# Eight-core transformer stack on Trainium2: one barrier fewer a section, keep-warm matmuls behind sections, and cross attentions that compute values by feature

## The chip, the cores and the metric

The kernel runs on the eight cores of one Trainium2 chip. Cores 2b and 2b+1 hold sequence b of four, so each core has 512 tokens, as two chunks of 256. The metric is the device time of the slowest core, in microseconds (us). Before the change three runs had a median of 1055.88 us (1055.14 to 1060.96).

## The reference, cut to what matters

`x` has shape (4, 512, 256), the context `ctx_768` (4, 64, 192). Each of the four layers adds a cross attention and a feed-forward network to `x`, both on a layer norm without gain or bias.

```python
x = x + _L0_xattn_ref(_layernorm(x), ctx_768, ...)   # 16 heads of 64, no bias but b_out
x = x + _L0_ffn_ref(_layernorm(x), ...)              # mixture of three low-rank experts, 1024 hidden
x = x + _L1_xattn_ref(_layernorm(x), ctx_768, ...)   # 8 heads of 32, biases
x = x + _L1_ffn_ref(_layernorm(x), ...)              # ternary weights, 8-bit activations, conv
x = x + _L2_xattn_ref(_layernorm(x), ctx_768, ...)   # 16 heads of 16, output through a 2-layer net
x = x + _L2_ffn_ref(_layernorm(x), ...)              # six layers of local attention and gated net
x = x + _L3_xattn_ref(_layernorm(x), ctx_768, ...)   # 16 heads of 16
x = x + _L3_ffn_ref(_layernorm(x), ...)              # a shared expert and two of eight routed ones
# a cross attention, here L1's
q, k, v = x @ Wq.T + bq, y @ Wk.T + bk, y @ Wv.T + bv      # then split into heads
attn = softmax(einsum('bhqd,bhkd->bhqk', q, k) / sqrt(D_HEAD))
out = einsum('bhqk,bhkd->bhqd', attn, v)
return out.transpose(0, 2, 1, 3).reshape(b, s, 256) @ Wo.T + bo
```

## The kernel before, in words

The program is a row of nine sections, in this order: start (constants), l0x, l0f, l1x, l1f, l2x, l2f, l3x, l3f, and a store. The letter x stands for a cross attention, f for a feed-forward part. Each section is a block with one program per engine: TensorE (PE), VectorE (DVE), ScalarE (ACT), GpSimd (POOL) and SyncE (SP), which issues most loads. A section's work is a list `order` written out by hand; each engine walks the list and does what concerns it, with semaphores between engines. So the place of an entry in the list is its place in every engine's queue. When a section's block ends, all engines meet at the block's exit; then POOL clears the section's semaphores (line 96), and all engines meet again (`all_engine_barrier`, line 97).

`x` stays in SBUF, transposed, 256 features as two tiles of 128 partitions. Every section starts with a layer norm (lines 109 to 158): PE multiplies with a matrix that gives the mean (131), DVE subtracts it (143), ACT squares (152), PE gives the variance (137), ACT takes its logarithm and an exponential of minus half of that (156, 158), and DVE scales (148). `keep_warm` (103) puts matmuls of zeros into PE's queue. `split_matmul` (37 to 43) makes an fp32 product of three passes, from a rounded high part and a bf16 rest.

`cross_attention` (418 to 915) serves l0x, l1x, l2x and l3x. SPLIT is true for l0x alone, whose 1024 attention features are more than the 256 of `x`. A section runs a lead for chunk 0, then `heads(b)` and `tail(b)` for both chunks (l3x for one). The lead holds the norm, the keys (`key`: PE at 591, DVE spreads the keys of each head into its own block with one operation a head, 784 and 786), the values (`val_in`: 600, ACT copies into `vblk` at 870) and the queries (625). The rooms `vblk`, `mT` and `negpair` are cleared at the head of DVE's program (767 to 773). In a chunk's scores PE makes rough scores by token (`chunk`, 641), DVE takes the maximum of each head (801), PE turns it (`maxturn`, 668) and then for each pair of heads makes exact scores (655) less the maximum (660); ACT exponentiates (885). `value` (679) takes the exponentials as weights and a pair's values and ones columns as moving data, so the outcome has tokens in its partitions; DVE takes the reciprocal (811) and multiplies (818). `turn` (691) transposes back to features, ACT copies with the value bias (876). Then come `out` (707), or `up` and `down` (719, 727), and `update` (826).

In l0x, DVE and ACT split the normalised tokens of a chunk (`xn_low` at 841, `xn_high` at 900) and the query weights (838, 897). POOL splits `wo` (567, 569) and then the weights of l0f (237, 239). Section l0f (`mole`, 2690 to 2960) runs both chunks; DVE also prepares l1f's weights there, in pieces: sums (282), scales (301), clamps (308), each a 128x512 operation.

Of the kernel before, what the change touches and what calls it, by code (L numbers as in the profile page):

```python
# [7 lines left out]
F32R = mybir.dt.float32r  # L8
# [14 lines left out]
CK = ((0, 128), (1, 64))  # L23
EPS = 1e-5
# [51 lines left out]
class Section:  # L76

    def __init__(self, nc, ctx, name, signals=None):
        self.nc, self.ctx, self.name = nc, ctx, name
        self.signals = signals or ctx  # L80
        self.numbers = []
# [9 lines left out]
    def block(self):  # L91
        def clear():
# [68 lines left out]
class CrossWeights:  # L161


    def __init__(self, nc, ctx, signals, name, A, w, scale_in=None):
# [9 lines left out]
        self.bq, self.bk, self.bv = (s.sb(n, [P, NC]) if self.biased else None for n in ("bq", "bk", "bv"))  # L174
# [5 lines left out]
        self.n_vectors = 16 * (1 + 3 * self.biased + self.ffn + (scale_in is not None))  # L180
# [8 lines left out]
    def load_others(self, sp):  # L189
        w = self.w  # L190
        for k, rows in CK:
            sp.dma_start(self.wv[0:rows, k, :], w["wv"][k * P:k * P + rows, :]).then_inc(self.wv_loaded.sem, 16)
        vectors = [(self.bo, w["bo"])]
        if self.biased:
            vectors += [(self.bq, w["bq"]), (self.bk, w["bk"]), (self.bv, w["bv"])]
# [222 lines left out]
def cross_attention(nc, K, name, H, hd, W, scale=1.0, chunks=tuple(range(B)), ahead=(), split=None):  # L418
# [27 lines left out]
    with ExitStack() as ctx:  # L446
# [4 lines left out]
        b1, bq, bk, bv, bo, qscale = W.b1, W.bq, W.bk, W.bv, W.bo, W.qscale  # L451
# [8 lines left out]
        rec = s.sb("recip", [P, 2, NT, 2])  # L460
        otok = s.sb("out_by_token", [P, NT, A])
# [15 lines left out]
        ctx_loaded, vclear = K.ctx_loaded, s.sig("vblk_cleared")  # L477
# [6 lines left out]
        o_ready, rec_ready, o_norm = s.sig("out_ready", NP), s.sig("recip_ready", NP), s.sig("out_normed", NP)  # L484
# [75 lines left out]
        if SPLIT or split is not None:  # L560
            @block.gpsimd
            def _(pool):
# [7 lines left out]
                if split is not None:  # L570

                    split.split(pool)

        @block.tensor
        def _(pe):
# [118 lines left out]
            def out(b, c):  # L694
# [5 lines left out]
                pe.wait_ge(ot_taken.sem, ot_taken.at(b, c + 1))  # L700
# [31 lines left out]
            for what, b, *at in pe_lead + order:  # L732
# [29 lines left out]
                elif what == "down":  # L762
                    down(b, *at)

        @block.vector
        def _(dve):
            dve.memset(vblk[:, :, :], 0.0)
            dve.memset(mT[:, :], 0.0)
            dve.memset(negpair[:, :, :], 0.0).then_inc(vclear.sem, 1)
            dve.wait_ge(vclear.sem, 1)  # L770
            dve.tensor_copy(negpair[0:16, :, :], K.negident[:, :].rearrange("h (j e) -> h j e", e=1).broadcast_to([16, 16, KEYS]))
            dve.memset(vblk[0:KEYS, :, hd:hd + 1], 1.0)
            dve.memset(vblk[KEYS:P, :, OW - 1:OW], 1.0).then_inc(vclear.sem, 1)

            def key(n):
                dve.wait_ge(k_ready.sem, n + 1)
                if n == 0:
                    dve.wait_ge(vec_loaded.sem, W.n_vectors)
                for i in range(KC):
                    c = n * KC + i  # L780
                    keys = ps[:, KEY_BANKS[n], i * KEYS:(i + 1) * KEYS]
                    for j in range(nh):
                        if biased:
                            ins = dve.tensor_scalar(kblk[:, c, j, :], keys, bk[:, c:c + 1], K.rows(hd, j), ALU.add, ALU.mult)
                        else:
                            ins = dve.tensor_scalar(kblk[:, c, j, :], keys, K.rows(hd, j), None, ALU.mult)
# [11 lines left out]
            def chunk(b, n):  # L798
# [3 lines left out]
                                  AX.X, ALU.max).then_inc(s_max.sem, 1)  # L802

# [25 lines left out]

            for what, b, *at in dve_lead + order:  # L830
# [2353 lines left out]
```

## Time and profile before

| | us |
|---|---|
| median of three runs | 1055.88 |
| the profiled execution | 1058.82 |
| its span, core 5, the slowest | 1057.0 |
| spans of the other cores | 1043.7 to 1054.5 |
| PE busy in the span | 977.2 (92%) |
| DVE, ACT, POOL busy | 611.6, 492.0, 427.6 |
| l0x, l0f, l1x, l2x: 6 to 97, 99 to 158, 158 to 196, 244 to 303 | PE busy 81.8, 47.8, 34.6, 54.0 |
| l2f: 303 to 990 | PE busy 657 |
| l3x, l3f: 990 to 1021, 1021 to 1054 | PE busy 27.4, 27.7 |

The page gives busy time and its share of the span for each engine; the granted clock of TensorE is given for windows of the span, 1.00 being full speed (2.4 GHz) and 0.50 half (1.2 GHz). A timeline row has a start, a duration, the engine, the line of the kernel, the operation, what it writes and reads, a count where equal neighbours were put together, and in brackets the idle time ahead of it with what ended it.

### The profile page before, as it was taken

How to read it: one execution, taken by the hardware profiler on the slowest of the kernel's cores; microseconds unless marked ns; L12 is line 12 of the kernel's file. 1: busy time of each engine (PE TensorE's matmuls, PEld its weight loads, DVE VectorE, ACT ScalarE, POOL GpSimd, SP SyncE). 2: the span in 40 equal slices, each digit the busy share in tenths (PEclk: the TensorE clock that was granted, in tenths of full speed). 3: DMA queues.
4: the chain of work that ended last, by engine and by line, in shares of the span. 5: the costliest groups of instructions: out<-in, count | busy, mean ns of one | idle time of the engine just before them, and what ended most of it. 6: DMA issues, size and time to landing. Idle time of an engine off the chain costs nothing. (4 is left out here: it accounts for less than half of the span.)

```text
span 1057.0 us, 22694 instructions; the slowest of 8 cores (1043.7 to 1057.0 us)
## 1 busy us (share of the span) xinstructions
PE 977.2 (92%) x9129; PEld 675.5 (64%) x9129; DVE 611.6 (58%) x1422; ACT 492.0 (47%) x1039; POOL 427.6 (40%) x404
## 2 busy tenths in 40 slices
PE   8799879898989999999999999999998999899887
PEld 4476656534755777676757677775867676656555
DVE  4443674576336575757576576747664767553632
ACT  2233212342235565647564575646564765453132
POOL 0800230206506555619371566528372853460000
PEclk8899988999889999999999999999999999899799
DMA  8201500004012232222422333122513341333000
GB/s 215 75 2 50 175 1 1 1 1 121 22 40 51 72 94 81 71 65 51 130 60 47 77 98 118 31 66 57 145 41 88 81 129 51 85 79 88 1 1 11
DMA packets 57444, 70.66 MB, mean 67 GB/s; under 512 B 19136, under 2 KB 39548, under 8 KB 57084
## 3 DMA queue, kind: packets, MB, share of 16 engines
q1 hardware_dynamic: 57340, 69.21, 24.2%
q8 instruction: 73, 1.20, 0.5%
q14 instruction: 31, 0.25, 0.1%
HBM read 58.28 MB, written 0.26 MB: 55 GB/s over the span
## 5 line engine op out<-in xcount | busy, mean ns | idle before, releaser
L41 PE MATMUL l2f_ps<-l2f_in_wqkv,l2f_xs 128*128 128x512 f32 x272 | 153.8, 565 | 0.5 <-DVE l2f_sin_part L2308 0.4
L2501 POOL TENSOR_TENSOR l2f_w_low<-l2f_in_weight_slots,l2f_w 128x512 bf16<-128x512 f32 (+4 forms) x84 | 66.9, 807 | 161.0 <-ACT l2f_w L2592 160.8
L2488 POOL TENSOR_TENSOR l2f_by_token<-l2f_by_token,l2f_sin_part 128x512 f32<-128x512 f32 x90 | 114.8, 1283 | 28.2 <-DVE l2f_sin_part L2308 28.1
L2501 POOL TENSOR_TENSOR l2f_in_wqkv_low<-l2f_in_weight_slots,l2f_in_wqkv 128x512 bf16<-128x512 f32 x60 | 76.5, 1288 | 90.6 <-ACT l2f_in_wqkv L2592 90.3
L42 PE MATMUL l2f_ps<-l2f_in_wqkv_low,l2f_xs 128*128 128x512 bf16 x272 | 106.3, 391 | 0.0
L43 PE MATMUL l2f_ps<-l2f_in_wqkv,l2f_xs_low 128*128 128x512 bf16 x272 | 105.7, 389 | 0.0
L42 PE MATMUL l2f_ps<-l2f_lows,l2f_w 128*128 128x256 bf16 (+10 forms) x374 | 100.3, 270 | 0.0
L2496 POOL TENSOR_TENSOR l2f_by_token<-l2f_by_token,l2f_rnorm 128x512 f32<-128x512 f32 x90 | 92.5, 1044 | 8.3 <-ACT l2f_rnorm L2550 7.2
L2157 PE MATMUL l2f_ps<-l2f_qT,l2f_wo 128*128 128x256 f32 (+1 forms) x384 | 87.2, 378 | 3.7 <-ACT l2f_qT L2587 2.1
L2304 DVE TENSOR_TENSOR l2f_by_token<-l2f_ps,l2f_in_rotary 128x512 f32<-128x512 f32 x90 | 61.6, 684 | 46.7 <-ACT l2f_qk_squares L2534 45.9
L41 PE MATMUL l2f_ps<-l2f_xn_high,l2f_w 128*128 128x256 f32 (+7 forms) x242 | 80.3, 350 | 0.4 <-DVE l2f_lows L2370 0.4
L2157 PEld LDWEIGHTS l2f_ps<-l2f_qT,l2f_wo 128*128 128x128 f32 x384 | 70.5, 202 | 14.0 <-ACT l2f_qT L2587 2.8
L2534 ACT ACTIVATE l2f_qk_squares<-l2f_ps 128x512 f32<-128x512 f32 x90 | 53.6, 595 | 51.6 <-PE l2f_ps L43 48.2
L2320 DVE TENSOR_REDUCE l2f_max_by_token<-l2f_ps 128x4 f32<-128x512 f32 (+1 forms) x96 | 57.4, 639 | 27.6 <-PE l2f_ps L2059 27.6
L2379 DVE SCALAR_TENSOR_TENSOR l2f_ps<-l2f_ps,l2f_b,l2f_gate 128x256 f32<-128x256 f32 (+7 forms) x66 | 30.0, 455 | 69.9 <-ACT l2f_gate L2613 69.7
L41 PEld LDWEIGHTS l2f_ps<-l2f_in_wqkv,l2f_xs 128*128 128x128 f32 x272 | 51.6, 190 | 28.3 <-issue 3.6
L42 PEld LDWEIGHTS l2f_ps<-l2f_in_wqkv_low,l2f_xs 128*128 128x128 bf16 x272 | 26.4, 97 | 65.4 <-issue 62.3
L43 PE MATMUL l2f_ps<-l2f_xn_high,l2f_w_low 128*128 128x256 bf16 (+7 forms) x242 | 63.4, 263 | 0.0
L2327 DVE RECIPROCAL l2f_recip<-l2f_ps 128x4 f32<-128x4 f32 (+1 forms) x96 | 16.8, 175 | 79.0 <-PE l2f_ps L2127 79.0
L2308 DVE TENSOR_TENSOR l2f_sin_part<-l2f_ps,l2f_in_rotary 128x512 f32<-128x512 f32 x90 | 61.1, 679 | 0.0
L2309 DVE TENSOR_REDUCE l2f_sumsq<-l2f_qk_squares 128x8 f32<-128x512 f32 x90 | 60.7, 674 | 0.0
L2024 PE MATMUL l2f_ps<-ident,l2f_by_token 128*128 128x128 f32 x360 | 54.4, 276 | 4.3 <-POOL l2f_by_token L2496 2.8
(488 smaller groups left out, 2283.6 us busy)
## 6 DMA issues: line engine op xcount, KB each, us to landing
l2f_in_weight_slots<-in_L_ffn_Wqkv SPq DMA_DIRECT2D x72, 256.0 KB, 3.3
l2f_v_by_window<-l2f_v_by_window SPq DMA_DIRECT2D x40, 260.0 KB, 3.9
l2f_in_weight_slots<-in_L_ffn_W SPq DMA_DIRECT2D x36, 256.0 KB, 2.9
l2f_wo<-in_L_ffn_Wo SPq DMA_DIRECT2D x6, 1024.0 KB, 6.1
l2f_in_rotary<-in_rotary SPq DMA_DIRECT2D x6, 512.0 KB, 5.5
l0f_in_w<-in_L_ffn_W SPq DMA_DIRECT2D x2, 1024.0 KB, 11.9
l1f_in_weights<-in_L_ffn_w SPq DMA_DIRECT2D x2, 1024.0 KB, 9.2
l0x_in_wq<-in_L_xattn_w_q SPq DMA_DIRECT2D x1, 1024.0 KB, 8.9
```

The source lines that it names most:

```text
L41: pe.matmul(out, weights[0].bitcast(F32R), moving[0].bitcast(F32R), start=start, stop=False)
L42: pe.matmul(out, upper(weights[0]), moving[1], start=False, stop=False)
L43: return pe.matmul(out, weights[1], upper(moving[0]), start=False, stop=stop)
L2024: ins = pe.transpose(ps[:, bank, c * P:(c + 1) * P], qk_tok[:, t % 2, u * BANK + c * P:u * BANK + (c + 1) * P], K.ident[:, :])
L2157: ins = pe.matmul(ps[:, Y_BANK, m * T + first:(m + 1) * T], wo[:, p, m * P:(m + 1) * P], qT[:, p, first:T], start=p == 0 and m == 0, stop= ...
L2304: dve.tensor_tensor(to, part, cos, ALU.mult)
L2308: dve.tensor_tensor(sn, swapped, sin, ALU.mult).then_inc(qk_taken.sem, 1)
L2309: dve.tensor_reduce(ss[:, t, u, :], sq[:, n % 2, :].rearrange("p (h d) -> p h d", d=hd), AX.X, ALU.add).then_inc(sum_ready.sem, 1)
L2320: dve.tensor_reduce(top, tiles, AX.X, ALU.max).then_inc(rough_maxed.sem, 1)
L2488: pool.tensor_tensor(part, part, tsn[:, n % 2, :], ALU.add).then_inc(rope_ready.sem, 1)
L2496: pool.tensor_tensor(view, view, r, ALU.mult).then_inc(tok_ready.sem, 1)
L2501: pool.tensor_tensor(low, raw, w, ALU.subtract).then_inc(done.sem, 1)
```

## The change

Section ends: line 97's barrier goes; a section's semaphores are released one section later. WARM_END puts keep-warm matmuls at the end of seven sections, and l0f and l3f get more of them inside.

Small cross attentions (l1x, l2x, l3x): the value bias is loaded as one more row of `wv`, against a row of ones in the context. `value` takes the values, and a block of ones, as weights and the exponentials (128x256) as moving data, so the outcome has features in its partitions, and beside it the denominators; a group of GP head pairs (two in l1x, four in l2x and l3x) fills 128 partitions. Then ACT takes Ln and Exp of the denominators and DVE multiplies once per group. The transposes and their copies go. The keys of several heads are spread by one DVE operation. The rooms are cleared behind the centring and behind the scaling.

In l0x the lead has another order, the keys are spread by two operations, and POOL waits with l0f's weights for chunk 1's split tokens. The clamps of l1f's weights move from l0f's DVE program to l1x's.

```diff
-WARM = {"start": 10, "l0f": (4, 6, 7), "l1f": (4, 3, 3, 4, 6, 4, 4), "l3f": (5, 6, 8), "l0x": (2, 4, 3, 6, 4, 5, 15), "l1x": (3, 2, 2, 3, 3, 3), "l2f": (10, 6, 13), "l2x": (3, 2, 2, 3, 3, 3), "l3x": (3, 2, 2, 3, 3, 3)}
+WARM = {"start": 10, "l0f": (4, 6, 7, 5, 4, 2), "l1f": (4, 3, 3, 4, 6, 4, 4), "l3f": (7, 8, 17), "l0x": (2, 4, 3, 6, 4, 5, 15), "l1x": (3, 2, 2, 3, 3, 3),
+        "l2f": (10, 6, 13), "l2x": (3, 2, 2, 3, 3, 3), "l3x": (3, 2, 2, 3, 3, 3)}
+WARM_END = {"l0x": 4, "l0f": 4, "l1x": 4, "l1f": 12, "l2x": 4, "l2f": 8, "l3x": 4}
...
+        self.retired = None if signals else ExitStack()
+        self.signals = signals or self.retired
...
-            self.nc.all_engine_barrier()
+            release_signals()
+            RETIRED.append(self.retired)
 
         self.ctx.callback(clear)
         return self.ctx.enter_context(self.nc.Block())
+
+
+RETIRED = []
+
+
+def release_signals():
+
+    while RETIRED:
+        RETIRED.pop().close()
...
+        if self.biased:
+            for c in range(self.A // P):
+                sp.dma_start(self.wv[ONE_ROW:ONE_ROW + 1, 1, c * P:(c + 1) * P], w["bv"][:, c:c + 1].rearrange("p a -> a p"), allow_slow_non_contiguous=True)\
+                    .then_inc(self.wv_loaded.sem, 16)
...
-            pe_lead = [("mean", 0), ("warm", 0, FREE_BANK, WARM[name][6]), ("key", 0, 0), ("var", 0), ("key", 0, 1), ("val_in", 0)]
-            dve_lead = [("mean", 0), ("query_weights", 0, 0), ("scale", 0), ("query_weights", 0, 1), ("split", 0), ("key", 0, 0), ("key", 0, 1)]
-            act_lead = [("mean", 0), ("query_weights", 0, 0), ("query_weights", 0, 1), ("var", 0), ("split", 0), ("val_in", 0)]
+            pe_lead = [("mean", 0), ("warm", 0, FREE_BANK, WARM[name][6]), ("var", 0), ("key", 0, 0), ("key", 0, 1)]
+            dve_lead = [("mean", 0), ("scale", 0), ("split", 0), ("query_weights", 0, 0), ("query_weights", 0, 1), ("key", 0, 0), ("key", 0, 1)]
+            act_lead = [("mean", 0), ("var", 0), ("split", 0), ("query_weights", 0, 0), ("query_weights", 0, 1)]
         else:
             pe_lead = dve_lead = act_lead = [("mean", 0), ("key", 0, 0), ("var", 0), ("val_in", 0), ("scale", 0)]
         lead = [("warm", 0, FREE_BANK, W_XN)]
-        lead += [("query", 0, c) for c in range(NC)] + [("mean", 1)] * (B > 1)
+        lead += [("query", 0, c) for c in range(NC)] + [("mean", 1)] * (B > 1) + [("val_in", 0)] * SPLIT
...
+                    if SPLIT:
+                        pool.wait_ge(xn_split.sem, xn_split.at(1, 1))
...
-                    for k, rows in CK:
+                    for k, rows in ((0, P), (1, ONE_ROW + biased)):
...
+                if not SPLIT:
+                    c, rows = j // GP, slice(j % GP * 2 * hd, (j % GP + 1) * 2 * hd)
+                    pe.matmul(ps[rows, c, 0:T], vblk[:, j, :], prob[:, j % 4, :], start=True, stop=True)
+                    pe.matmul(ps[rows, c, T:2 * T], own[:, :], prob[:, j % 4, :], start=True, stop=True).then_inc(o_ready.sem, 1)
+                    return
...
+                    pe.wait_ge(o_norm.sem, o_norm.at(b, NC))
+                    if b + 1 < B:
+                        pe.wait_ge(q_taken.sem, q_taken.at(b + 1, NC))
...
+            keep_warm(K, pe, ps[:, QUERY_BANK, :], WARM_END[name])
...
+            def value_room():
+                dve.memset(vblk[:, :, :], 0.0).then_inc(cleared.sem, 1)
+                if SPLIT:
+                    dve.wait_ge(cleared.sem, 1)
+                    dve.memset(vblk[0:KEYS, :, hd:hd + 1], 1.0)
+                    dve.memset(vblk[KEYS:P, :, OW - 1:OW], 1.0).then_inc(cleared.sem, 1)
+                else:
+                    dve.memset(own[:, :], 0.0).then_inc(cleared.sem, 1)
+                    dve.wait_ge(cleared.sem, 2)
+                    dve.memset(own[0:KEYS, 0:hd], 1.0)
+                    dve.memset(own[KEYS:P, hd:2 * hd], 1.0)
+
+            def max_room():
+                dve.memset(mT[:, :], 0.0)
+                dve.memset(negpair[:, :, :], 0.0).then_inc(cleared.sem, 1)
+                dve.wait_ge(cleared.sem, 3)
+                dve.tensor_copy(negpair[0:16, :, :], K.negident[:, :].rearrange("h (j e) -> h j e", e=1).broadcast_to([16, 16, KEYS]))
...
+                banked = ps[:, KEY_BANKS[n], 0:KC * KEYS]
+                if biased:
+                    rows = K.rows(hd, 0, nh).rearrange("p (j o) -> p j o", o=1).broadcast_to([P, nh, KEYS])
+                    for i in range(KC):
+                        c = n * KC + i
+                        keys = banked[:, i * KEYS:(i + 1) * KEYS].rearrange("p (o n) -> p o n", o=1).broadcast_to([P, nh, KEYS])
+                        ins = dve.scalar_tensor_tensor(out=kblk[:, c, :, :], in0=keys, scalar=bk[:, c:c + 1], in1=rows,
+                                                       op0=ALU.add, op1=ALU.mult)
+                else:
+                    rows = K.rows(hd, 0, nh).rearrange("p (c j o) -> p c j o", c=1, o=1).broadcast_to([P, KC, nh, KEYS])
+                    keys = banked.rearrange("p (c o n) -> p c o n", c=KC, o=1).broadcast_to([P, KC, nh, KEYS])
+                    ins = dve.tensor_tensor(kblk[:, n * KC:(n + 1) * KC, :, :], keys, rows, ALU.mult)
...
+            def value_by_feature(b, c):
+
+                dve.wait_ge(rec_ready.sem, rec_ready.at(b, c + 1))
+                dve.tensor_tensor(oT[:, c, :], ps[:, c, 0:T], rec[:, c, :], ALU.mult).then_inc(o_norm.sem, 1)
...
+                    if b == 0 and not SPLIT:
+                        value_room()
...
+                if what == "out" and b == 0:
+                    share = -(-len(between) // NC)
+                    for work, n in spare[:share]:
+                        work(dve, n)
+                    spare = spare[share:]
...
+            def denominators(b, c):
+                act.wait_ge(o_ready.sem, o_ready.at(b, GP * (c + 1)))
+                act.activation(lden[:, c, :], ps[:, c, T:2 * T], ACT.Ln).then_inc(log_den.sem, 1)
+                act.wait_ge(log_den.sem, log_den.at(b, c + 1))
+                act.activation(rec[:, c, :], lden[:, c, :], ACT.Exp, scale=-1.0).then_inc(rec_ready.sem, 1)
...
+            keep_warm(K, pe, ps[:, RING[0], :], WARM_END["l2f"])
...
-        W_VAR, W_XN, W_UP = WARM["l0f"]
+        W_VAR, W_XN, W_UP, W_VAR_NEXT, W_LOW_NEXT, W_TURN = WARM["l0f"]
...
-            order += [("mean", b + 1)] * more + [("down", b, c) for c in range(4)] + [("var", b + 1)] * more
+            order += [("mean", b + 1)] * more + [("down", b, c) for c in range(4)] + [("warm", LOW_BANK, W_VAR_NEXT), ("var", b + 1)] * more
...
-            order += [("down", b, c) for c in range(5, 8)] + [("turn", b, 1)] + [("low", b + 1, 0)] * more
+            order += [("down", b, c) for c in range(5, 8)] + [("warm", UP_BANK, W_TURN)] * (1 - more) + [("turn", b, 1)]
+            order += [("warm", UP_BANK, W_LOW_NEXT), ("low", b + 1, 0)] * more
...
-                elif what == "down" and b == 1:
-                    bitnet_in.clamp_piece(dve, *at)
...
-            cross_attention(nc, K, "l1x", 8, 32, l1x_in, scale=32 ** -0.5)
+            cross_attention(nc, K, "l1x", 8, 32, l1x_in, scale=32 ** -0.5, between=[(l1f_in.clamp_piece, n) for n in range(8)])
```

## Rows read from the trace of the kernel before

**Rows 1.** Windows, core 5: length, busy (count) PE, PEld, DVE, ACT, POOL, clock, DMA, GB/s.
```profile
48.00:54.60 6.60, 4.30 (x16) 3.37 (x17) 2.16 (x1) 0.77 (x2) 1.60 (x1) 0.50 0.00 0
130.00:137.00 7.00, 7.00 (x32) 5.12 (x33) 5.09 (x18) 0.21 (x1) 0.00 (x0) 0.53 0.00 0
153.20:167.50 14.30, 11.22 (x30) 7.07 (x31) 7.79 (x25) 3.74 (x7) 0.00 (x0) 0.52 0.00 0
283.70:293.70 10.00, 10.00 (x43) 7.70 (x42) 2.44 (x12) 2.22 (x6) 0.00 (x0) 0.50 0.00 0
303.00:990.00 687.00, 657.08 (x7483) 466.36 (x7483) 431.10 (x959) 386.96 (x822) 351.03 (x336) 0.98 0.29 77
986.80:1000.90 14.10, 11.16 (x31) 7.36 (x31) 8.65 (x27) 3.36 (x6) 0.00 (x0) 0.52 0.00 0
```

**Rows 2.** Line 97's barrier, ACT's queue, nine times: ns, first and last start.
```profile
L97 ACTq DRAIN  x9: 8/14/14, 5.9 to 1053.2; - x9
...
L97 ACTq EVENT_SEMAPHORE  x9: 17/17/17, 6.2 to 1053.7; - x9
```

**Rows 3.** Timeline, DVE and POOL in l0x; last, the lines view of PE, 38 to 56.
```profile
19.73 0.69 DVE L841 TENSOR_TENSOR l0x_xn_low<-l0x_squares,l0x_xn_high 128x512 bf16<-128x512 f32 x1
...
44.77 4.83 POOL L239 TENSOR_TENSOR l2f_in_wqkv_low<-l0f_in_w,l2f_in_wqkv 128x2048 bf16<-128x2048 f32 x1
...
45.94 4.22 DVE L841 TENSOR_TENSOR l0x_xn_low<-l0x_squares,l0x_xn_high 128x512 bf16<-128x512 f32 x1 [0.70 <-ACT l0x_xn_high L900]
...
L41 PE MATMUL l0x_ps<-l0x_xn_high,l0x_wq_high 128*128 128x256 f32 x5 | 2.6, 520 | 6.4 <-DVE l0x_xn_low L841 6.4
```

**Rows 4.** Timeline, lead of l0x.
```profile
8.11 4.51 PE L106 MATMUL l0x_ps<-zeros 128*128 128x512 bf16 x15
...
16.22 2.87 PE L591 MATMUL l0x_ps<-ctx,l0x_in_wk 128*128 128x64 f32 x16
...
20.67 8.08 PE L600 MATMUL l0x_ps<-l0x_in_wv,ctx 128*128 128x512 f32 x8 [1.57 <-DMA l0x_in_wv<-in_L_xattn_w_v]
...
28.79 1.21 ACT L870 ACTIVATE l0x_vblk<-l0x_ps 64x512 f32<-64x512 f32 x2 [9.45 <-PE l0x_ps L600]
...
36.78 0.40 PE L641 MATMUL l0x_ps<-l0x_kblk,l0x_qT 128*128 128x128 bf16 x4
```

**Rows 5.** Timeline, l0f: variance of chunk 1, and the section's end.
```profile
121.89 1.13 PE L137 MATMUL l0f_ps<-l0f_squares,mean_matrix 128*128 128x256 f32 x4 [1.43 <-ACT l0f_squares L152]
...
147.66 0.38 PE L2769 MATMUL l0f_ps<-ident,l0f_lowrankT 128*128 128x128 f32 x2
...
148.59 3.45 DVE L308 TENSOR_SCALAR l1f_in_weights<-l1f_in_weights 128x512 f32<-128x512 f32 x5
...
151.96 0.41 DVE L2880 TENSOR_REDUCE l0f_lowrank<-l0f_ps 128x64 f32<-128x256 f32 x1
...
154.11 0.69 PE L2791 MATMUL l0f_ps<-ident,l0f_gated 128*128 128x128 f32 x2 [3.91 <-DVE l0f_gated L2892]
```

**Rows 6.** Timeline, leads of l1x, l2x and l3x.
```profile
158.19 2.04 PE L131 MATMUL l1x_ps<-x,mean_matrix 128*128 128x256 f32 x4 [1.70 <-PEq L97]
...
166.34 1.30 PE L106 MATMUL l1x_ps<-zeros 128*128 128x512 bf16 x3
...
167.48 1.89 PE L625 MATMUL l1x_ps<-l1x_squares,l1x_in_wq 128*128 128x256 f32 x8
...
246.59 4.12 DVE L784 TENSOR_SCALAR l2x_kblk<-l2x_ps,l2x_in_bk,headrows 128x64 f32<-128x64 f32 x16
...
990.37 2.05 PE L131 MATMUL l3x_ps<-x,mean_matrix 128*128 128x256 f32 x4 [2.94 <-PEq L97]
```

**Rows 7.** Lines view of l1x (158 to 196): values, transposes; timeline, low-rank parts in l0f.
```profile
L679 PE MATMUL l1x_ps<-l1x_vblk,l1x_prob 128*128 128x66 f32 x32 | 4.1, 271 | 0.2 <-DVE l1x_out_by_token L818 0.2
...
L691 PE MATMUL l1x_ps<-ident,l1x_out_by_token 128*128 128x128 f32 x8 | 1.3, 279 | 0.0
...
145.85 1.07 PE L2784 MATMUL l0f_ps<-l0f_hidden,l0f_in_a_r 128*32 128x256 f32 x16
```

More of the change, by code:

```diff
@@ L415, in load, with cross_attention @@
             sp.dma_start(dst, src).then_inc(self.down_loaded.sem, 16)
-def cross_attention(nc, K, name, H, hd, W, scale=1.0, chunks=tuple(range(B)), ahead=(), split=None):
+def cross_attention(nc, K, name, H, hd, W, scale=1.0, chunks=tuple(range(B)), ahead=(), split=None, between=()):
     B = len(chunks)
@@ L459, in cross_attention @@
         prob = s.sb("prob", [P, 4, T])
-        rec = s.sb("recip", [P, 2, NT, 2])
-        otok = s.sb("out_by_token", [P, NT, A])
+        if SPLIT:
+            rec = s.sb("recip", [P, 2, NT, 2])
+            otok = s.sb("out_by_token", [P, NT, A])
+        else:
+            own = s.sb("ones_of_head", [P, 2 * hd])
+            lden = s.sb("log_denominators", [P, NC, T])
+            rec = s.sb("recip", [P, NC, T])
         oT = s.sb("outT", [P, NC, T])
@@ L508, in tail @@
             if ffn:
-                main = [("turn", b, 0), ("turn", b, 1)] + [("up", b, f) for f in range(HF)] + [("down", b, f) for f in range(HF)]
+                main = [("up", b, f) for f in range(HF)] + [("down", b, f) for f in range(HF)]
+            elif not SPLIT:
+                main = [("out", b, c) for c in range(NC)]
             else:
@@ L823, in update @@
                 dve.wait_ge(y_ready.sem, y_ready.at(b, 1))
+                if b == 0 and not biased:
+                    dve.wait_ge(vec_loaded.sem, W.n_vectors)
                 for m in range(KD):
@@ L828, in update @@
                 ins.then_inc(x_done.sem, 1)
+            if SPLIT:
+                value_room()
+                max_room()
+            spare = list(between)
             for what, b, *at in dve_lead + order:
@@ L832, in _ @@
                     ln.dve_center(dve, b, K.x[:, :, chunks[b], 1:T + 1])
+                    if b == 0 and not SPLIT:
+                        value_room()
                 elif what == "scale":
                     ln.dve_scale(dve, b)
+                    if b == 0 and not SPLIT:
+                        max_room()
                 elif what == "query_weights":
@@ L854, in _ @@
                     dve.tensor_copy(mT[0:H, :], ps[0:H, 7, 0:T]).then_inc(mt_taken.sem, 1)
-                elif what == "value":
+                elif what == "value" and SPLIT:
                     value(b, *at)
+                elif what == "value" and at[0] % GP == GP - 1:
+                    value_by_feature(b, at[0] // GP)
                 elif what == "update":
                     update(b)
+                if what == "out" and b == 0:
[3 more added lines that the diff above has]
+                    spare = spare[share:]
         @block.scalar
@@ L869, in val_in @@
                     src = ps[half, V_BANK:V_BANK + VB, 0:VW].rearrange("p a (j g e) -> p (a j) g e", g=2, e=hd)
-                    ins = act.activation(vblk[half, :, g * (hd + 1):g * (hd + 1) + hd], src[:, :, g, :], ACT.Copy)
+                    first = g * OW // 2
+                    ins = act.activation(vblk[half, :, first:first + hd], src[:, :, g, :], ACT.Copy)
                 ins.then_inc(v_taken.sem, 1)
@@ L908, in _ @@
                     exponential(b, *at)
+                elif what == "value" and not SPLIT and at[0] % GP == GP - 1:
+                    denominators(b, at[0] // GP)
                 elif what == "turn":
@@ L1078, in _ @@
                 down(c)
-            warm(12)
+            warm(WARM_END["l1f"])
         @block.vector
@@ L2858, in _ @@
                     lora2(b)
+            keep_warm(K, pe, ps[:, UP_BANK, :], WARM_END["l0f"])
         @block.vector
```

63 lines of the change are left out of this document (27 added, 36 removed).

## The prediction

> **What bounds the kernel now.** The table of stages and windows comes first: TensorE (PE) is busy for 657.08 of the 687.00 us of the local transformer at a granted clock of 0.98 [rows 1]. The change puts only eight matmuls behind that stage, so the other 370 us hold all that can move. There the same view shows stretches in which PE is busy but granted half its clock: 4.30 busy us of 48.0 to 54.6, all 7.00 of 130 to 137, 11.22 of 153.2 to 167.5, all 10.00 of 283.7 to 293.7, 11.16 of 986.8 to 1000.9, each at 0.50 to 0.53, the 1.2 GHz level [rows 1]. Work in them costs twice what it costs elsewhere: the same four records of a mean or variance take 2.04 us in [rows 6] and 1.13 us in [rows 5]. Second come the lines and the timeline, read for what PE waits on: a stall of 6.4 us in l0x [rows 3], one of 3.91 us at the end of l0f [rows 5], and the start of each section, where PE waits for barrier line 97 [rows 2, 6]. The chain of waits names only the last 2% of the span, so it is not used.
>
> The sum goes against the profiled execution, 1058.82 us (span 1057.0 on core 5); the three runs have a median of 1055.88, 2.94 us lower. I take the sum from the profiled one and subtract it from the median.
>
> **The change part by part.**
>
> *Barriers.* Line 97's barrier runs nine times. From the drains to the release it took 6.2 − 5.9 = 0.3 us the first time and 1053.7 − 1053.2 = 0.5 the last [rows 2]; no engine starts the next section before it. The block's own exit barrier stays, and the clearing of semaphores stays on POOL, which has nothing at a section's start. Nine times 0.5 is **−4.5**; between −2.7 (0.3 each) and 0, if the exit barrier hides it.
>
> *The stall in l0x.* DVE's xn_low of chunk 1 took 4.22 us, while that of chunk 0, the same shape, took 0.69 [rows 3]. Beside the slow one POOL splits l0f's weights (4.83 us from 44.77). PE waited 6.4 us for xn_low, then ran on at half clock. The change lets POOL begin that split only behind xn_low of chunk 1, so both DVE operations have POOL idle. The four split operations, at most 4.83 us each, under 20 us, move to about 38 to 58; their reader, l0f, follows the whole of l0x's heads and tails, so I expect them covered. What DVE does then in l0x reads PSUM, and I cost it nothing; were it slowed too, up to +3. Gain **−6.4**, and the 4.30 half-clock us after the stall [rows 1] become 2.15: **−2.1** (0 if the clock falls anyway).
>
> *Lead of l0x.* Now queries start after val_in: 20.67 + 8.08 = 28.75, chunks at 36.78, so queries with warm and mean(1) take 8.0 [rows 4]. After: fifteen warm matmuls end at 8.11 + 4.51 = 12.6; variance 1.13 [rows 5] gives 13.8; two key blocks of 2.87 [rows 4] give 19.5; the query weights, moved behind the normalisation on ACT and DVE, I estimate ready by then. Queries end at 27.5. Then val_in, 8.08 at the half clock it has now or 4.04 at full, and its ACT copies, 1.21 [rows 4], for which the first chunk waits: this wait was hidden and is on the path now. Chunks start at 32.8 or 36.8: −4.0 to 0. PE has no gap between 8.1 and 27.5, so I expect full clock; some wait for query weights remains: **−3.3**.
>
> *l0f.* At the end of l0f the gates (line 2880) begin at 151.96, behind five clamps of l1f's weights that began at 148.59 and took 3.45, though the transposes they read ended at 148.04; PE then idled 3.91 us [rows 5]. With the clamps gone the gates move up 3.3; two warm matmuls stand ahead of the transposes only: **−3.2** (bounds −2.5 to −3.9). Warm matmuls fill PE's idle 1.43 us ahead of var(1) [rows 5] and a like gap ahead of the next low-rank matmuls: they take idle time, thus nothing themselves. Behind that gap the 7.00 us at 0.53 [rows 1] would be 3.7 at full clock; −3.3 to 0, I take **−2.0**. The clamps go to DVE in l1x at the two outs of chunk 0, eight at 3.45/5 = 0.69 are 5.5 us at the price paid beside POOL, which is idle in l1x; they stand between the chunk maxima of chunk 1 and the maxturn that PE's next heads wait for, but in l1x DVE waits for PE more than it works: **+0.5** (0 to +5.5).
>
> *Leads of the small cross attentions.* In l1x five PE groups from mean to warm fill 158.19 to 167.48 at half clock [rows 1, 6]; at full clock 4.7, but the chain would then end last: mean and variance at 1.13, centre, squares and scale near 0.69 each, rstd in two parts and the hand-overs, an estimate of 6.2. The l0f end that feeds it loses its idle stretch and gets four warm matmuls: **−3.1** (−1.8, mean and variance alone, to −4.6). In l2x sixteen key operations take 4.12 us on DVE ahead of scale [rows 6]; two operations of 128x512, each as the 0.69 of xn_low [rows 3], take 1.4. Of the 2.7 freed I take half, since scale also waits for rstd: **−1.4** (0 to −2.7). In l3x the lead starts cold after PE idled 2.94 us [rows 6]; eight warm matmuls at 1.30/3 = 0.43 [rows 6] take 3.4, so the section starts about 0.9 + 3.4 − 2.94 = **+1.4** later (0 to +1.9), but half of l1x's gain follows: **−1.6** (0 to −3.1).
>
> *Values.* Now a pair of head pairs costs 4.1/4 = 1.03 us of PE in l1x [rows 7]. After: four fp32 matmuls of 128x256, each two records of 1.89/8 = 0.236 [rows 6], so 0.47: 1.89 in series. But the low-rank parts, eight such matmuls into four column groups, took 1.07 for sixteen records [rows 7], not 3.8. Here the order is V, O of one group, then V, O of the next: O can lie beside the next V only, three rounds of 0.47, 1.42. That is +0.39, for sixteen pairs (four in l1x, eight in l2x, four in l3x) +6.2; in series +13.8; in two rounds −1.3. l2x pays more than 1.03 today where it is cold, so I take **+5.0**. The transposes go: 1.3 us in l1x's two chunks [rows 7], 0.65 in each of five: −3.2 to 0, **−2.5**. The chain behind the last value (Ln, Exp, multiply instead of reciprocal, multiply, transpose, copy) I leave even, ±0.3 a chunk. The bias row costs one row of contraction and two tiny loads in an earlier section: nothing. Nothing either for the first up's new wait (the next chunk's queries, taken before its scores), for l0x's update waiting for vectors loaded long before, and for l3f's thirteen more warm matmuls, which fill idle PE; uncovered, at 4.51/15 = 0.30 [rows 4], they cost 3.9.
>
> The Trainium skill, TensorE: Matmul & The Clock Gate, Part 3: Packing small matmuls — row/col tiling, says that 32-row outputs in distinct column groups run side by side, and measured 2.38 times for three. By that figure a pair would cost, as an estimate, 1.89/2.38 = 0.79, and the sum would have −3.8 in place of +5.0; the row of the low-rank parts agrees with overlap, but there neighbours always have different groups.
>
> *l2x heads.* The 10.00 busy us at 0.50 [rows 1] follow chunk 0's tail; without transposes and waits for token order PE has fewer gaps there: −5.0 to 0, **−2.0**.
>
> Sum: −4.5 −6.4 −2.1 −3.3 −3.2 −2.0 +0.5 −3.1 −1.4 +1.4 −1.6 +5.0 −2.5 −2.0 = −25.2. 1058.82 − 25.2 = 1033.6; against the median 1055.88 − 25.2 = 1030.7, said as **1030**.
>
> **Rivals.**
> *The clock does not come back.* For it: in l3x's lead PE is busy 11.16 of 14.1 us and still at 0.52 [rows 1]. Lost are 2.1, 2.0, 2.0, 1.3 of l1x, 1.6 of l3x and the 3.3 of l0x's lead: 12.3, so 1043.
> *Values run in series.* For it: V and O of one head pair share a column group, and other work may stand between pairs. 13.8 for 5.0: 1039. Both together: 1052, no change within what can be told.
> *More overlap and clock than I grant.* Values at −1.3 (−6.3), l2x heads −3.0, l0f −1.3, leads −4.3: 1016.
> *Slower: the local transformer's clock.* If the denser sections ahead of it left it a lower clock, PE-bound 657 us grow as its inverse: 0.98 to 0.93 costs 657 × 0.054 = 35 us, against 25 gained: 1066. It decides below 0.945, where the loss equals the gain. For it: 0.98, not 1.00, is granted now. Against: no instruction of the stage changes, and it starts from a section at its end at full load as before.
> *It does not do what it says.* If the exit barrier costs what line 97 cost, only 4.5 is lost: 1035, inside the forecast.
>
> **How the numbers follow.** Forecast 0.55 (own range 1021 to 1038), clock 0.16, values 0.12, both 0.04, more 0.10, slower 0.03. Leaving out the tail of "both" and "slower" and the ends of "more" gives 1014 to 1046. A measurement tells about 0.5%, 5.3 us, from no change. Faster is all but "both" and "slower", 0.93, of which I give 0.01 to no change: 0.92, 0.05, 0.03.
>
> **What would show it.** PE's wait for xn_low of chunk 1 gone, and that operation at 0.69; chunks of l0x at about 33; gates of l0f right behind hidden_low; no line-97 waits; l1x queries six us after its mean; value groups of l1x near 1.4 us a pair; the granted clock of the windows above near 1. I am wrong if the clock there stays at 0.5, if values take 1.9, or if DVE's clamps or ACT's Ln and Exp are what PE waits for in l1x.

## The result and the profile after

The changed kernel took 1024.92 us (median of four runs), the kernel before, beside it on the same chip, 1056.97: a ratio of 0.969, 95% interval 0.9636 to 0.9744, 32 us less. One of the four, 1113.77 us, fell into a state in which the cores of one die have a lower granted clock; ratios here leave such runs out, and of experiment 10's profile, which met it in l2f, only the other sections are used. The profiled execution took 1027.89, with a span of 1025.7 us on core 7, now the slowest.

The gain by section, from the traces: a section lasts from its first ScalarE table load to the next section's (l3x therefore holds the first part of l3f, whose first load comes late). Means of the eight cores, in us:

| kernel | l0x | l0f | l1x | l1f | l2x | l2f | l3x+ | rest |
|---|---|---|---|---|---|---|---|---|
| before | 91.2 | 58.7 | 37.5 | 48.5 | 58.1 | 680.9 | 34.3 | 34.0 |
| after | 81.7 | 54.5 | 34.6 | 48.2 | 52.4 | 681.7 | 26.0 | 32.1 |

Without l2f a core spends 368.6 us before and 335.7 after, the start of 6.2 us ahead of l0x counted in: 32.9 less. l2f itself did not change as a mean, but in one execution its eight cores lie between 679.1 and 687.6, and the longest of them is core 7. That scatter of 8 us decides which core is slowest and blurs any edit worth less, so the edits below are read from section means with l2f left out.

Windows of core 7, with the columns of [rows 1]: the lead of l0x, l0f's chunk 1, l0f's end with l1x's lead, l2x's heads, l2f, l3x's lead.

```profile
14.90:24.60 9.70, 9.70 (x37) 7.29 (x37) 3.65 (x4) 1.86 (x4) 2.51 (x1) 0.50 1.01 302
117.00:124.00 7.00, 6.21 (x34) 4.44 (x33) 5.90 (x19) 1.04 (x3) 0.00 (x0) 0.76 0.01 2
139.70:150.00 10.30, 9.49 (x27) 5.97 (x28) 2.96 (x9) 2.30 (x3) 0.00 (x0) 0.56 0.01 2
230.00:280.00 50.00, 46.95 (x244) 27.84 (x244) 16.31 (x34) 15.76 (x40) 31.77 (x30) 1.00 0.25 70
283.00:960.00 677.00, 648.72 (x7444) 459.46 (x7445) 424.05 (x943) 385.89 (x819) 349.48 (x330) 0.99 0.29 77
963.00:976.00 13.00, 11.07 (x53) 7.18 (x54) 8.44 (x20) 3.30 (x7) 0.00 (x0) 1.00 0.00 0
```

Two of the half-clock stretches of [rows 1] are gone on every core, in l2x and in l3x's lead. l0f's chunk 1 still has one, half as long on most cores. l1x's lead, at half clock on all cores before, has a long stretch left on cores 4, 5 and 7 alone. In l0x's lead, PE is busy for all 9.70 us of 14.9 to 24.6 and has 0.50 of its clock. That stretch is not new: [rows 1] leave it out, but the kernel before had one like it a little later, when the values ran (core 5):

```profile
20.80:30.60 9.80, 9.80 (x15) 3.01 (x16) 3.16 (x16) 1.19 (x2) 5.77 (x2) 0.50 1.02 297
```

The timeline of core 7 after the change:

```profile
11.79 7.88 PE L621 MATMUL l0x_ps<-ctx,l0x_in_wk 128*128 128x64 f32 x32
...
29.12 4.18 PE L630 MATMUL l0x_ps<-l0x_in_wv,ctx 128*128 128x512 f32 x8
...
34.69 0.70 PE L671 MATMUL l0x_ps<-l0x_kblk,l0x_qT 128*128 128x128 bf16 x8 [1.39 <-ACT l0x_vblk L949]
...
136.54 0.41 DVE L2967 TENSOR_REDUCE l0f_lowrank<-l0f_ps 128x64 f32<-128x256 f32 x1
...
139.74 0.44 PE L2877 MATMUL l0f_ps<-ident,l0f_gated 128*128 128x128 f32 x2 [1.20 <-DVE l0f_gated L2979]
...
143.78 2.04 PE L145 MATMUL l1x_ps<-x,mean_matrix 128*128 128x256 f32 x4 [0.30 <-PEq L2778]
...
965.45 1.90 PE L120 MATMUL l2f_ps<-zeros 128*128 128x512 bf16 x8
...
967.65 1.10 PE L145 MATMUL l3x_ps<-x,mean_matrix 128*128 128x256 f32 x4 [0.30 <-PEq L1834]
...
973.07 1.99 PE L655 MATMUL l3x_ps<-l3x_squares,l3x_in_wq 128*128 128x256 f32 x8 [0.23 <-DVE l3x_squares L162]
```

The 32 key records took 7.88 us, where two groups of 2.87 stood before [rows 4]. The values run at full clock, 4.18 for 8.08 [rows 4], and the first score chunk waits 1.39 us for ACT's copies of them. PE's idle time at the end of l0f is 1.20 for 3.91 [rows 5]. l1x and l3x start 0.30 us after PE's last work, for 1.70 and 2.94 [rows 6], since warm matmuls stand there. In l3x the mean is at full clock (1.10 for 2.05) and the queries start 5.4 us after it. The source view of xn_low in l0x, whose second operation took 4.22 [rows 3]:

```profile
L912 DVE TENSOR_TENSOR l0x_xn_low<-l0x_squares,l0x_xn_high x2: 693/693/693, 14.1 to 42.0; 128x512 bf16<-128x512 f32 x2
```

Both take 0.69. The values, from the lines view of l1x and then the timeline of one round of l3x, against [rows 7]:

```profile
L706 PE MATMUL l1x_ps<-l1x_prob,l1x_vblk 128*64 128x256 f32 x16 | 2.6, 401 | 0.0
L707 PE MATMUL l1x_ps<-l1x_prob,l1x_ones_of_head 128*64 128x256 f32 x16 | 2.5, 379 | 0.0
...
981.58 0.63 PE L706 MATMUL l3x_ps<-l3x_prob,l3x_vblk 128*32 128x256 f32 x4
982.04 0.61 PE L707 MATMUL l3x_ps<-l3x_prob,l3x_ones_of_head 128*32 128x256 f32 x4
982.58 0.70 PE L685 MATMUL l3x_ps<-l3x_qT,l3x_kblk 32*128 32x256 f32 x4
```

The program order is values, ones, values, ones (V, O, V, O). The trace has the four value records together, then the four of ones: the second head pair's values started beside the first's, ahead of the first's ones. The next work starts 1.00 us after the first record. Counted in this way, and not by the 1.03 of busy time in [rows 7], a single round at full clock took 0.81 to 0.91 us before. The last two rounds of a chunk run together: 2.08 to 2.17 us before, and now 1.93 in l1x and 1.70 in l3x, where they lie in four different column groups. Added up, the values of l1x take 3.97 us for 3.85 before and those of l3x 3.68 for 3.90, so the values cost PE what they cost before (core 7 now, core 5 then).

### The profile page after: what moved, and what is told of

Same layout as the page of the kernel before. It is cut to its first block and busy times, and to the rows that moved or that the text cites. A ratio compares the mean times of both kernels' runs of the same rounds, so it can differ in the third digit from the quotient of the medians.

```text
span 1025.7 us, 22518 instructions; the slowest of 8 cores (1012.3 to 1025.7 us)
## 1 busy us (share of the span) xinstructions
PE 965.0 (94%) x9146; PEld 658.0 (64%) x9146; DVE 588.4 (57%) x1324; ACT 496.6 (48%) x1049; POOL 428.0 (42%) x404
## 3 DMA queue, kind: packets, MB, share of 16 engines
q1 hardware_dynamic: 57772, 69.21, 24.6%
```

## The experiments

Twelve kernels ran, each the changed kernel with one edit, or a few. A size below is the difference of the sum of section means without l2f (335.7 for the changed kernel); ratios are against the kernel before. The intervals of all twelve ratios overlap with the changed kernel's, so the ratios rank none of these edits. Each size rests on one execution of either kernel, and sections that an edit leaves alone differ between runs by up to 1.3 us (l0f 53.3 to 54.6), so a size under about 1.5 us says little.

**1. The barrier back.**

```diff
+            self.nc.all_engine_barrier()
             release_signals()
```

> The changed kernel with the second all-engine barrier put back behind each of its nine section ends, and nothing else. Theory (the sum's barrier term): each barrier stands on the path between one section's update and the next section's mean, about 0.5 us each, so the time rises by some 4.5 us over the changed kernel's 1025, and the idle time of TensorE at each section's first mean rises from about 0.3 to 0.8 us. Rival: the block's own exit barrier costs the same alone, engines wait there already, so the second one adds under 1 us in all. A third outcome: the longer idle time also lowers the granted clock of the lead behind it (l1x or l3x start at half clock on all cores), which would cost 2 to 6 us more than the barriers.

Ratio 0.9748 (0.9672 to 0.9824); 339.9, 4.2 us more. The waits of PE at l1x, l1f and l2x, from the timeline of its slowest core:

```profile
142.16 2.05 PE L146 MATMUL l1x_ps<-x,mean_matrix 128*128 128x256 f32 x4 [0.75 <-PEq L101]
179.59 1.97 PE L1074 MATMUL l1f_ps<-x,mean_matrix 128*128 128x256 f32 x8 [1.12 <-PEq L101]
228.19 1.10 PE L146 MATMUL l2x_ps<-x,mean_matrix 128*128 128x256 f32 x4 [0.92 <-PEq L101]
```

In the changed kernel (core 7) these waits are 0.30, 0.38 and 0.64. In all, the barrier is near the sum's 4.5 us, but not in nine equal parts: l1x grew by 1.6, with six cores at half clock in its lead for three, l2x, l3x+ and the rest by 0.7 to 0.9 each, l0x and l0f not at all.

**2. GpSimd's split early.**

```diff
-                    if SPLIT:
-                        pool.wait_ge(xn_split.sem, xn_split.at(1, 1))
```

> The changed kernel without GpSimd's wait for chunk 1's split tokens, so that it splits l0f's weights right behind wo, as before. Theory: the stall returns. scale and xn_low of chunk 1 take 3.5 to 4.2 us in place of 0.7, TensorE idles some 5 to 6 us ahead of the queries of chunk 1 and runs at half clock after it; l0x, 81.7 us as a mean of the eight cores, grows to 88 to 90. Rival: with the new order of the lead, chunk 1's normalisation is earlier or later against GpSimd's work and meets wo's split alone, so l0x grows under 2 us.

Ratio 0.9732 (0.9667 to 0.9798); l0x 88.1, 6.4 more, in all 5.2. The stall is back, in the timeline:

```profile
40.43 2.97 DVE L162 TENSOR_TENSOR l0x_squares<-l0x_centered,l0x_rstd 128x512 f32<-128x512 f32 x1
...
42.93 4.83 POOL L258 TENSOR_TENSOR l2f_in_wqkv_low<-l0f_in_w,l2f_in_wqkv 128x2048 bf16<-128x2048 f32 x1
44.10 4.21 DVE L910 TENSOR_TENSOR l0x_xn_low<-l0x_squares,l0x_xn_high 128x512 bf16<-128x512 f32 x1 [0.70 <-ACT l0x_xn_high L980]
```

PE's wait for it is 5.8 us. The rival falls.

**3. No warm matmuls behind the sections.**

```diff
-WARM_END = {"l0x": 4, "l0f": 4, "l1x": 4, "l1f": 12, "l2x": 4, "l2f": 8, "l3x": 4}
+WARM_END = {"l0x": 0, "l0f": 0, "l1x": 0, "l1f": 12, "l2x": 0, "l2f": 0, "l3x": 0}
```

> The changed kernel with no keep-warm matmuls behind the sections, except l1f's twelve that stood there before. Theory A: these matmuls are what keeps the clock up in the next lead. Without them the leads of l0f, l1x and l3x are at half clock on all cores: l1x 34.6 to about 37, l3x with the first part of l3f 26.0 to about 30, together 6 to 9 us slower. Theory B: the clock stays because the barrier and the idle stretches ahead are gone; then l1x and l3x change under 0.5 us each and the section ends are as long as before.

Ratio 0.9728 (0.9661 to 0.9795); l1x 36.9 (+2.3), l3x+ 29.3 (+3.4), l0f 53.8 (−0.7); 4.8 in all. Core 7's l3x, in the timeline:

```profile
960.98 2.04 PE L145 MATMUL l3x_ps<-x,mean_matrix 128*128 128x256 f32 x4 [2.01 <-PEq L1834]
...
969.73 1.89 PE L655 MATMUL l3x_ps<-l3x_squares,l3x_in_wq 128*128 128x256 f32 x8
```

The lead is at half clock and takes 8.75 us, for 5.42 with the warm matmuls. Theory A holds for l1x and l3x, with less than its 6 to 9 us. It misses for l0f, whose lead keeps its full clock on all cores.

**4. The clamps back in l0f.**

```diff
+                elif what == "down" and b == 1:
+                    bitnet_in.clamp_piece(dve, *at)
-cross_attention(nc, K, "l1x", 8, 32, ..., between=[(l1f_in.clamp_piece, n) for n in range(8)])
+cross_attention(nc, K, "l1x", 8, 32, ...)
```

> The changed kernel with the eight clamps of l1f's weights back in VectorE's program of l0f's second chunk instead of in l1x. Theory: the gates of l0f's second product start behind five clamps again, 3 us later, TensorE idles near 4 us there in place of 1.2, and l1x starts at half clock on every core; l0f 54.5 to about 57.5 us, l1x 34.6 to 36 (the clamps gone there saves at most 0.5). Rival: the clamps cost as much in l1x as in l0f, so the two move against each other and the sum changes under 1 us.

Ratio 0.9678 (0.9598 to 0.9759); l0f 57.8 (+3.2), l1x 33.4 (−1.2), 1.7 in all. The timeline has the gates behind the clamps as before:

```profile
137.34 3.45 DVE L327 TENSOR_SCALAR l1f_in_weights<-l1f_in_weights 128x512 f32<-128x512 f32 x5
140.71 0.41 DVE L2967 TENSOR_REDUCE l0f_lowrank<-l0f_ps 128x64 f32<-128x256 f32 x1
...
142.87 0.69 PE L2877 MATMUL l0f_ps<-ident,l0f_gated 128*128 128x128 f32 x2 [3.53 <-DVE l0f_gated L2979]
```

The 3.2 is as summed; the rival, under 1 us in all, is just missed. Two things of the theory missed: l1x did not go cold on every core (two of eight), and the clamps cost l1x more than 0.5; among the cores with the shorter l1x it is 33.2 to 34.1 with them and 32.7 to 33.1 without.

**5. l0x's lead in the old order.**

```diff
-            pe_lead = [..., ("var", 0), ("key", 0, 0), ("key", 0, 1)]
+            pe_lead = [..., ("key", 0, 0), ("var", 0), ("key", 0, 1), ("val_in", 0)]
-        lead += [("query", 0, c) ...] + [("mean", 1)] * (B > 1) + [("val_in", 0)] * SPLIT
+        lead += [("query", 0, c) ...] + [("mean", 1)] * (B > 1)
```

> The changed kernel with the order of l0x's lead as it was before on all three engines (keys around the variance, query weights ahead of the scaling, values ahead of the queries); the merged key operations stay. Theory: the new order is worth what the first chunk's start shows, a mean of 37.3 us before and 34.5 after, so l0x, 81.7 us as a mean of eight cores, grows by 2 to 3 us. Rival: the gain in the lead is that of the merged key operations alone (two of 0.69 us for sixteen that took 3.16), so l0x changes by under 0.7 us.

Ratio 0.972 (0.966 to 0.978); l0x 84.8, 3.2 more, in all 2.5, and the first score chunk at a mean of 37.9 us for 34.6. The theory holds.

**6. Warm matmuls between the key blocks.**

```diff
-("key", 0, 0), ("key", 0, 1)]
+("key", 0, 0), ("warm", 0, FREE_BANK, 6), ("key", 0, 1)]
```

> The changed kernel with six warm matmuls between the two key blocks of l0x's lead. In the changed kernel the granted clock falls to 0.50 while TensorE is busy with the key matmuls, without a gap. Theory A: it is the kind of work, narrow fp32 matmuls, that lets the clock fall; with six wide matmuls of zeros among them it stays up, the second key block takes 2.9 us in place of near 5 and the queries start as early or earlier in spite of 1.3 us more work, all at full clock; l0x is 2 to 3 us shorter. Theory B: the clock falls there whatever stands between; then l0x is 1.3 to 2.6 us longer.

Ratio 0.9709 (0.9625 to 0.9793); l0x 80.7, 1.0 less. The cores differ; the same window of core 7, then of core 3:

```profile
14.90:24.60 9.70, 9.70 (x70) 7.65 (x69) 3.65 (x4) 3.90 (x9) 1.74 (x1) 1.00 1.07 287
...
14.90:24.60 9.70, 9.70 (x36) 6.57 (x34) 3.72 (x5) 2.00 (x2) 0.29 (x1) 0.57 1.01 293
```

On cores 0, 1 and 7 the clock stays up, the first chunk comes at 31.2 to 31.7 and l0x takes 77.7 to 77.8; on the others the clock falls all the same, and l0x takes 80.7 to 84.2. Neither theory holds for all cores: with wide work among the keys the clock falls on five cores of eight, for eight of eight without it (and on six of eight in experiments 11 and 12).

**7. Values in the middle of the queries.**

```diff
+            queries = queries[:NC // 2] + [("val_in", 0)] + queries[NC // 2:NC - 2] + [("val_out", 0)] + queries[NC - 2:]
```

> The changed kernel with l0x's value matmuls in the middle of the eight query blocks, and ScalarE's copies of them ahead of the last two queries' copies, instead of behind the queries and the next mean. Theory: TensorE's wait of 1.39 us for the value room ahead of the first score chunk goes, and with it the half-clock stretch of 35 to 39; l0x is 1.4 to 2.5 us shorter. Rival: the wait only moves, as the value weights have not landed (20.7 us before) or ScalarE's copies hold the query banks, so l0x changes by under 0.5 us.

Ratio 0.9624 (0.9572 to 0.9676); l0x 79.4, 2.3 less, first chunk at 32.6, with no wait for ACT ahead of it. l0f came out 2.0 shorter, l1x 0.6, 5.0 in all, though nothing in those two differs. In l0f's chunk 1 the clock stays at 1.00 on all eight cores here, where it falls on all eight in the changed kernel, and two cores instead of three have a long half-clock stretch in l1x's lead. Why an edit in l0x does this is open.

**8. Values by token.**

```diff
-    OW = 2 * (hd + 1) if SPLIT else 2 * hd
+    OW = 2 * (hd + 1)
...
-                    pe.matmul(ps[rows, c, 0:T], vblk[:, j, :], prob[:, j % 4, :], ...)
-                    pe.matmul(ps[rows, c, T:2 * T], own[:, :], prob[:, j % 4, :], ...)
```

> The changed kernel with the small cross attentions' values by token as before: two matmuls a head pair with the exponentials as weights, reciprocal and multiply per pair, transposes and copies; the value bias stays a row of the values. The prediction's step: values by feature cost 5.0 us more on TensorE and save 2.5 of transposes, so this kernel would be 2.5 us faster. Theory from the trace after: the two head pairs of a round run side by side in all four matmuls, 1.00 us a round against 1.03 before, so only the transposes and the longer chain come back and this kernel is 2.5 to 5 us slower over l1x, l2x and l3x (34.6, 52.4, 26.0 us as means of eight cores).

Ratio 0.97 (0.9655 to 0.9745); l1x 34.7 (+0.0), l2x 55.2 (+2.8), l3x+ 29.2 (+3.3), 5.3 in all. The windows show where it goes, core 0 and then core 7, l2x and l3x of each:

```profile
260.00:270.00 10.00, 10.00 (x54) 7.75 (x53) 3.25 (x16) 2.54 (x8) 0.00 (x0) 0.62 0.00 0
966.00:975.00 9.00, 8.57 (x59) 5.83 (x58) 3.71 (x15) 2.75 (x8) 0.00 (x0) 1.00 0.01 3
...
260.00:270.00 10.00, 9.82 (x63) 7.74 (x62) 2.45 (x12) 3.70 (x10) 0.00 (x0) 1.00 0.00 0
966.00:975.00 9.00, 9.00 (x45) 7.00 (x45) 2.99 (x15) 1.69 (x5) 0.00 (x0) 0.59 0.00 1
```

Core 0 falls to 0.62 in l2x and takes 56.9 us for it, core 7 stays at 1.00 and takes 52.1, just what it took with values by feature (52.2); in l3x+ it is the other way round, 27.0 on core 0 and 31.4 on core 7, for 26.0. So the direct price of the token form is nought in l1x and l2x and 1.0 in l3x; the rest is half-clock stretches that the feature form does not run into.

**9. Old keys, rooms cleared first.** All keys by one operation a head, `value_room()` and `max_room()` ahead of the loop.

```diff
-                        ins = dve.scalar_tensor_tensor(out=kblk[:, c, :, :], in0=keys, ...)
+                    for j in range(nh):
+                        ins = dve.tensor_scalar(kblk[:, c, j, :], keys, bk[:, c:c + 1], K.rows(hd, j), ALU.add, ALU.mult)
```

> The changed kernel with the keys spread by one operation per head again (sixteen in l0x, eight in l1x, sixteen in l2x and l3x) and with the rooms of l1x, l2x and l3x cleared at the head of VectorE's program again, ahead of the centring. Theory: what the six other one-part runs leave unexplained of the gain, some 9 us over eight cores as a mean without the local transformer, is this part: at full clock the leads wait for VectorE, so each of l2x and l3x is 2 to 3 us longer (key operations of 4.1 us stand between the centring and the scaling, and 1.8 us of clearing ahead of the centring), l1x 1 to 2, l0x 2; 7 to 10 together. Rival: the rest is an effect of several parts on the clock at once, which no single one brings back; then this run is under 4 us longer.

Ratio 0.9737 (0.9714 to 0.976); l2x 54.7 (+2.4), l3x+ 28.0 (+2.0), l1x 35.3 (+0.6), l0x 80.7 (−0.9), 3.7 in all. The rival's bound of 4 us holds, barely: this part does not account for the 9 us that the runs before it had left over. Its sixteen key operations stand ahead of the scaling as in [rows 6]:

```profile
226.25 4.11 DVE L836 TENSOR_SCALAR l2x_kblk<-l2x_ps,l2x_in_bk,headrows 128x64 f32<-128x64 f32 x16
230.29 0.67 DVE L162 TENSOR_TENSOR l2x_squares<-l2x_centered,l2x_rstd 128x512 f32<-128x512 f32 x1
```

**10 to 12. Towards a faster one.** Values in the middle, with more warm matmuls at l0f's end (10), with experiment 6 (11), with both (12).

```diff
-"l0f": (4, 6, 7, 5, 4, 2)
+"l0f": (4, 6, 7, 5, 4, 8)
+            order += [("warm", UP_BANK, 2)] * (1 - more) + [("lora2", b), ("update", b)]
-WARM_END = {"l0x": 4, "l0f": 4, ...
+WARM_END = {"l0x": 4, "l0f": 6, ...
```

> Values in the middle of l0x's queries, as in the run above, and more warm matmuls at the end of l0f: eight in place of two ahead of the second product's transposes, two ahead of its low-rank product, six in place of four at the section's end. Theory: on the cores whose l1x starts at half clock (35.8 to 38 us in place of 33.2) TensorE's idle 1.2 and 0.5 us at l0f's end are what let the clock fall; filled, all eight cores have l1x at 33.2 to 34.1 and l0f does not grow. Against the values in the middle alone (l1x 34.0 as a mean) 0.5 to 1 us as a mean, 2 us on the slowest core. Rival: the clock falls for another reason, l1x keeps its mean of 34 or more, and the six plus two plus two matmuls cost l0f 0.5 us or more.

> Values in the middle of l0x's queries and six warm matmuls between its key blocks. Theory: the clock stays at full through keys and queries on more cores than with either alone, the first score chunk starts near 29.5 us, and l0x falls from 79.4 (values in the middle) to about 77.5 as a mean of eight cores. Rival: as in the run with the key warm matmuls alone, the cores fall into two groups (77.7 and 81 to 84), and l0x changes by under 1 us as a mean.

> All three: values in the middle of the queries, six warm matmuls between the key blocks, more warm matmuls at l0f's end. Theory: the gains add, l0x near 77.5, l1x near 33.5, in all some 9 us under the changed kernel, near 1015 us for the slowest core. Rival: the parts meet in the same half-clock stretches and it stands within 2 us of the better one of the two runs beside it.

Ratios 0.9637 (0.9614 to 0.966), 0.9667 (0.9645 to 0.9689) and 0.9672 (0.963 to 0.9713). In 10 and in 12 l1x is 33.2 us on all eight cores, as the first theory said: with l0f's end filled, no core loses its clock there. That the idle time alone decides is not shown: with 3.53 us of it in experiment 4 only two cores had l1x at half clock, with 1.20 in the changed kernel three. Core 3 of run 10, from l0f's last product on, for the 0.56 of core 7 in the changed kernel:

```profile
136.00:146.00 10.00, 9.25 (x44) 5.74 (x43) 4.83 (x15) 3.67 (x7) 0.00 (x0) 1.00 0.01 2
```

l0x, however, stays between 76.5 and 81.8 in 11 and 12 (means 78.8, 79.2): the key warm matmuls add nothing that the values in the middle have not, and the 9 us that 12 was to gain were not reached. The intervals do not rank 7, 10, 11 and 12. Their sums of section means are 330.8, 329.4, 330.8 and 330.0, for 335.7: values in the middle of the queries, which all four have, are worth some 5 us, and what 10 to 12 add is within 1.4. So values in the middle are the edit to keep.

## Why the prediction came out as it did

The forecast was 1030, the measured time 1024.92, the sum of the terms −25.2, the gain 32. The near agreement is in part luck: terms missed to both sides. Put by section, the terms give about −12.3 in l0x, −5.7 in l0f, −2.5 in l1x, −3.0 in l2x and +0.4 in l3x; measured were −9.5, −4.2, −2.9, −5.7 and −8.3. So l0x and l0f gave less than the sum had, and l2x and l3x much more.

Held, within a us: the **barriers** in sum (−4.5; experiment 1 gives 4.2, part of it by the clock), the **end of l0f** (−3.2; 3.2), the size of **l0x's lead** (−3.3; 3.2), the **stall** itself (−6.4; PE's wait 5.8), and the keys of **l2x** (−1.4; 2.4 with the rooms, which the sum left out).

Missed:

- **Values**, the largest. The sum had +5.0 for the matmuls and −2.5 for the transposes. Three rounds of 0.47 were counted on the reading that the ones of a pair must pass before the next pair's values. The trace shows the two pairs side by side from the start, 1.00 us a round, and the values of l1x and l3x take 7.65 us together for 7.75 before: no cost. By the figure in the Trainium skill, TensorE: Matmul & The Clock Gate, Part 3: Packing small matmuls — row/col tiling, the estimate was 0.79; the trace lies between it and the forecast's 1.42. What the step did gain, 2.8 in l2x and 3.3 in l3x, is mostly clock (experiment 8), where the sum had −2.0 for l2x's heads and nothing for l3x's.
- **l3x.** The sum gave +1.4 for eight cold warm matmuls and half of l1x's gain behind them, −1.6. In the trace they take 1.90 us at full clock, hidden beside VectorE's update, and the lead is at full clock on every core: −8.3 for l3x+, of which experiments 3, 8 and 9 bring back 3.4, 3.3 and 2.0. That a good part of the half-clock lead [rows 1] would stay was the wrong step. Before, the clock fell around the idle 2.94 us ahead of the lead: inside them on five cores, shortly before them on three, core 5 among these. With matmuls of zeros in their place the lead ran at full clock.
- **The clock behind the stall** (−2.1) and in **l0f's chunk 1** (−2.0). Experiment 2 costs 6.4 in l0x where the sum had 8.5; why is not shown, but on four cores the changed kernel has another half-clock stretch behind the values. l0f lost 4.2, of which barrier and clamps are 3.7 by the sum, so chunk 1 gave about 0.5; its window is still at 0.76. In experiment 7, with the clock up there, l0f is 2.0 shorter still.
- **l0x's lead, the reason.** The sum expected full clock as PE would have no gap. PE had none and the clock fell, on all eight cores. The size held by luck: the keys and queries took longer, but the values behind them ran at full clock.
- **The clamps in l1x** (+0.5): 0.5 to 1.2.

The rival of the local transformer's clock is out: 0.99 for 0.98, and 681.7 us for 680.9. So is that of values in series (1.00 us a round, not 1.89). The clock came back in l2x and l3x, in part in l0f and l1x, and not in l0x's lead. The measured time lies between the forecast and the rival of more overlap and clock (1016), which had values a little cheaper than before and more clock in the leads and in l2x.

Undone one by one, the seven edits of experiments 1 to 5, 8 and 9 give 4.2, 5.2, 4.8, 1.7, 2.5, 5.3 and 3.7, together 27.4 of 32.9. The other 5.5 no single edit brings back. A part of it may be scatter: all seven are counted from the same execution of the changed kernel, so 0.5 us too much in that one takes 3.5 from the total. The warm matmuls inside l0f and l3f were not undone by themselves; parts that guard the same clock may cover for one another; which of these it is stays open.

## What to carry to other kernels

Read the granted clock by stretch before pricing an edit: here idle gaps of 1.2 and 2.0 us at the ends of l0f and l2f (experiment 3) cost 2.3 us in l1x and 3.4 in l3x, more than the gaps themselves, and a few matmuls of zeros in a wait that is there anyway bought them back. Look for an engine slowed by a neighbour's work (VectorE's 0.69 us grown to 4.2 beside GpSimd's split) ahead of looking for a faster operation. With eight cores, judge an edit of a few us by section means over all cores, since the slowest core is chosen by the scatter of a long section that the edit never touches.

## What was not expected of the hardware

TensorE's clock fell to 0.50 while it was busy for 9.70 of 9.70 us, with narrow fp32 key matmuls (128x64) and the queries behind them; it did so on all eight cores, and with six wide matmuls of zeros between the key blocks on five of them. The lead of the kernel before had such a stretch too, at 20.8 to 30.6. And of four matmuls in the order V, O, V, O, two column groups alternating by pair, the second V ran beside the first, ahead of the first O: a round of eight records took 1.00 us, not the 1.89 of a series, and two rounds in four column groups 1.70.
